# A three-part transformer kernel on eight cores: each engine gets its own step order, twelve gate/up blocks run ahead of the first down block, and the first q and key products use float32

### What does this kernel compute?

```python
def fwht(x):  # normalized Walsh-Hadamard transform over the last dim
    ...
def ffn(x):   # HIDDEN 256, INTER 1024, SCALE 64
    x = fwht(x * SU_ug) / SCALE
    x_up = x @ W_up.T * (Wscale_ug[:INTER] * SCALE)
    x_gate = x @ W_gate.T * (Wscale_ug[INTER:] * SCALE)
    x = silu(x_gate) * x_up
    x = fwht(x * SU_dp) / SCALE
    return x @ W_down.T * (Wscale_dp * SCALE)
def attn(x):  # H 16, DH 128
    q, k, v = (reshape(x @ W.T) for W in (Wq, Wk, Wv))
    scores = clip(q @ k.T / sqrt(DH), -1024, 1024) + alibi_mask   # causal
    return (softmax(scores) @ v) @ Wo.T
x = resid_pre                        # (2, 1024, 256), float32
x = x + 0.5 * ffn(layernorm(x))
x = x + attn(layernorm(x))
x = x + 0.5 * ffn(layernorm(x))
```

### What was edited?

- `SCHEDULE` is replaced by literal lists `PE_STEPS`, `ACT_STEPS`, `DVE_STEPS`, `POOL_STEPS` and `SP_STEPS`; the parts of a gate/up block (`silu`, `hid`, `hid_hi`, `hid_lo`) are steps of their own.
- TensorE does gate/up blocks 0 to 11 and the folding of the down weights ahead of down block 0. Blocks 0 to 3 and 8 to 11 of the gated values are kept in the still unused `value` and `keys` tensors. Blocks 12 to 15 come after the down blocks of group 0, and the down blocks of group 1 run in two token halves among the first items, scores and transposes of attention.
- The gated product is written over the up product in PSUM and split from there; an up bank is free again only when the low part is done (before: when the gated product is).
- The q and a items of quad 0 are plain float32 products on unsplit weights and queries, one in place of three.
- Inputs are laid out on the host so that each load is contiguous by partition; gate and up of one block come in one load; constants come in one load. GpSimd does both parts of the first two gate/up splits. VectorE does all the sums of the down weights; the output scale and the sign move from before them to the folded result and the up scale.
- Four warm-up products become three; the seven filler products after the first FFN go. The attention steps keep their operations, in orders of their own.

```diff
-WARM_UP = 4
+WARM_UP = 3
+UG_LOADS = [(0, 1), (1, 1), (2, 2), (4, 2), (6, 2)]
...
-SCHEDULE = schedule()
+PE_STEPS = [
+    ("warm_up",), ("ln1_turn", 0), ("ln1_turn", 1), ("had1", 0), ("had1", 1), ("up_gate", 0, 0), ("up_gate", 0, 1),
+    ("up_gate", 1), ("up_gate", 2), ("up_gate", 3), ("up_gate", 4), ("ln1_turn", 2), ("up_gate", 5), ("up_gate", 6),
+    ("had1", 2), ("up_gate", 7), ("up_gate", 8), ("up_gate", 9), ("up_gate", 10), ("dn_fold", 0), ("dn_fold", 1),
+    ("up_gate", 11), ("dn_fold", 2), ("dn_fold", 3), ("down", 0, None), ("down", 1, None), ("down", 2, None),
...
+    ("down", 3, None), ("down", 4, None), ("down", 5, None), ("down", 6, None), ("down", 7, None), ("up_gate", 12),
+    ("up_gate", 13), ("up_gate", 14), ("ln2_turn", 0), ("up_gate", 15), ("item", "q", 0, 0, 0),
+    ("item", "q", 0, 1, 0), ("down", 8, 0), ("item", "a", 0, 0, 0), ("item", "a", 0, 1, 0), ("down", 9, 0),
...
+ACT_STEPS = [
+    ("silu_table",), ("ln1_turn", 0), ("ln1_turn", 1), ("had1", 0), ("had1", 1), ("ug_hi", 2), ("silu", 0),
+    ("ug_hi", 3), ("hid_hi", 0), ("silu", 1), ("hid_hi", 1), ("silu", 2), ("ug_hi", 4), ("hid_hi", 2), ("silu", 3),
...
+DVE_STEPS = [
+    ("zeros",), ("ln1_stats", 0), ("ln1_stats", 1), ("ln1_apply", 0), ("consts",), ("ln1_apply", 1), ("ln1_turn", 0),
+    ("ln1_turn", 1), ("had1", 0), ("had1", 1), ("hid", 0), ("ln1_stats", 2), ("hid_lo", 0), ("hid", 1), ("hid_lo", 1),
+    ("ln1_stats", 3), ("hid", 2), ("ln1_apply", 2), ("ln1_apply", 3), ("hid_lo", 2), ("hid", 3), ("dn_sum", 0),
...
+POOL_STEPS = [
+    ("halves",), ("ln1_rstd", 0), ("ln1_rstd", 1), ("ug_hi", 0), ("ug_lo", 0), ("ug_hi", 1), ("ug_lo", 1),
+    ("ug_lo", 2), ("ln1_rstd", 2), ("ug_lo", 3), ("ln1_rstd", 3), ("ug_lo", 4), ("dn_lo", 1), ("weight", "v", 0),
...
     def pe_up_gate(self, e, n, half=None):
...
+        for s, (out_ps, read_by, done) in enumerate(((self.gate_ps, self.silu_done, self.gate_done),
+                                                     (self.up_ps, self.lo_done, self.up_done))):
+            if n >= 2 and half != 1:
+                e.wait_ge(read_by, n - 1)
...
+    def dve_hid(self, e, n):
+
+        j, ps = n % JC, self.up_ps[n % 2][:, 0:self.tokens]
+        e.wait_ge(self.up_done, n + 1)
+        e.wait_ge(self.silu_done, n + 1)
+        self.nc.vector.scalar_tensor_tensor(ps, ps, self.vec[:, VEC_UP + j:VEC_UP + j + 1],
+                                            self.silu[:, n % 2, :], ALU.mult, ALU.mult).then_inc(self.hid_done, 1)
...
+    def dve_hid_lo(self, e, n):
         e.wait_ge(self.hi_done, n + 1)
...
+        self.nc.vector.tensor_tensor(self.slots[n][LO], self.up_ps[n % 2][:, 0:self.tokens],
+                                     self.slots[n][HI].bitcast(F32), ALU.subtract).then_inc(self.lo_done, 1)
...
+        def hidden_places(own):
...
+            early = [in_value(0), in_value(2), in_keys(0, 0), in_keys(1, 0)]
+            late = [in_value(4), in_value(6), in_keys(0, 1), in_keys(1, 1)]
+            return early + own + late + own
...
+                    if quad == 0 and kind == "a":
+                        at = ab % 2 * D + i * P
+                        last = nc.tensor.matmul(cols, raw_weight(*weight)[:, at:at + P],
+                                                raw_q(ab // 2, part)[:, ab % 2, :], start=True, stop=True)
+                        continue
...
+                        if quad == 0:
+                            last = nc.tensor.matmul(cols, raw_weight(*weight)[:, at:at + DH],
+                                                    own_raw[:, c, part * P:(part + 1) * P],
+                                                    start=(c == 0), stop=(c == DC - 1))
+                            continue
...
-            for t in range(TT):
-                sp.dma_start(xs[:, t, :], x_v[:, t, :]).then_inc(x_tile_in[t], 16)
-            for n in range(2):
+            load_x(0, 0, 2)
+            load_x(1, 2, TT)
+            for n in range(3):
                 load_ug(n)
-            sp.dma_start(raw_dn[:, :, :], dn_t.rearrange("(j p) o -> p j o", p=P)).then_inc(dn_in, 16)
...
+            load_x(2, TT, KT)
+            load_ug(3)
+            sp.dma_start(raw_dn[:, :, :].rearrange("p j o -> p (j o)"), dn).then_inc(dn_in, 16)
+            load_ug(4)
...
             def keep_warm(n, products):
 
-                if n == 4:
-                    pe.wait_ge(x1_done, 2 * G)
-                else:
-                    pe.wait_ge(mix_lo, len(MIXES))
+                pe.wait_ge(mix_lo, len(MIXES))
...
+            def fold_scale(k):
+                dve.wait_ge(fold_ps, k + 1)
+                if k == 0:
+                    dve.wait_ge(ws_in, 16)
+                rows = ws_rows[:, :].unsqueeze(1).broadcast_to([P, 2, D])
+                nc.vector.tensor_tensor(fold_view(k), fold_view(k), rows, ALU.mult).then_inc(fold_scaled, 1)
```

More of the change, by code:

```diff
@@ L85, in score_parts @@
     return [(0, first)] + ([(first, width)] if first < width else [])
[L88 to L319, removed]
@@ L331, with steps @@
+def steps(kind, of=PE_STEPS):
+    return [s[1:] for s in of if s[0] == kind]
+ITEMS, WEIGHTS, MIXES = steps("item"), steps("weight", ACT_STEPS), steps("mix")
 TURNS = [(u, n) for (u,) in steps("turn") for n in range(len(turn_parts(u % KT)))]
@@ L333 @@
 FOLDS = steps("dn_fold")
-UG_FIRST = {first // P: n for n, (first, _) in enumerate(UG_CHUNKS) if first < INTER}
+FIRST_WEIGHTS = [("q", 0), ("q", 1), ("k", 0), ("k", 1)]
 EARLY_ITEMS = 12
@@ L341, in item_no, with is_raw, lo_no @@
     return ITEMS.index(item)
+def is_raw(kind, quad):
+    return kind == "q" and quad == 0
+def lo_no(*item):
+    return [i for i in ITEMS if not is_raw(*i[:2])].index(item)
 def through(events, last):
@@ L351, in item_bank_no @@
     n = item_no(*item)
+    if is_raw(*item[:2]) and item[3] == 1:
+        return 2 + item[2]
     if n < EARLY_ITEMS:
@@ L373, in weight_slot @@
     return {"q": pair % 2, "k": 2 + pair % 2, "v": 4, "o": 5}[kind]
+for of in (ACT_STEPS, DVE_STEPS):
+    assert steps("turn", of) == steps("turn") and steps("mix", of) == MIXES
+    assert [i for i in steps("item", of) if not is_raw(*i[:2])] == [i for i in ITEMS if not is_raw(*i[:2])]
+assert steps("weight", POOL_STEPS) == WEIGHTS == steps("weight", SP_STEPS) and steps("item", ACT_STEPS) == ITEMS
 class LayerNorm:
@@ L435, in pe_turn @@
                                                     y[:, t, c * P:(c + 1) * P], ident)
[L436 removed]
+                if part == parts[-1] and signal:
                     last.then_inc(self.turned, 1)
@@ L458, with __init__ @@
 class Ffn:
-    def __init__(self, nc, whole, place, name, tokens, banks, w_ug, w_dn, vec):
+    def __init__(self, nc, whole, place, name, tokens, banks, w_ug, w_dn, vec, slots=None, between=None):
         sb = lambda n, shape, dt=F32: place.enter_context(nc.sbuf_tensor(f"{name}_{n}", shape, dt))
@@ L468, in __init__, with block_before @@
         self.had_ps, self.had_hi, self.had_lo = sem("had_ps"), sem("had_hi"), sem("had_lo")
-        self.silu, self.hid = sb("silu", [P, 2, tokens]), sb("hid", [P, 2, tokens])
-        self.hid_t = sb("hid_t", [P, 4, 2, tokens], F32R)
-        self.gu_done, self.silu_done, self.hid_done = sem("gu_done"), sem("silu_done"), sem("hid_done")
+        if between:
+            between("silu")
+        self.silu = sb("silu", [P, 2, tokens])
+        if between:
+            between("hid_t")
+        self.hid_t = sb("hid_t", [P, LEAD, 2, tokens], F32R)
+        own = [[self.hid_t[:, k, w, :] for w in (HI, LO)] for k in range(LEAD)]
+        self.slots = slots(own) if slots else [own[n % LEAD] for n in range(JC)]
+        self.gate_done, self.up_done = sem("gate_done"), sem("up_done")
+        self.silu_done, self.hid_done = sem("silu_done"), sem("hid_done")
         self.hi_done, self.lo_done, self.down_done = sem("hi_done"), sem("lo_done"), sem("down_done")
         self.half_down_done = sem("half_down_done")
+    def block_before(self, n):
+        same = [m for m in range(n) if self.slots[m] is self.slots[n]]
+        return same[-1] if same else None
     def pe_had(self, e, turn, cols, banks, had, signed, lo_done, in_place):
@@ L504, in pe_up_gate @@
         tokens = slice(0, self.tokens) if half is None else slice(half * per_half, (half + 1) * per_half)
+        for s, (out_ps, read_by, done) in enumerate(((self.gate_ps, self.silu_done, self.gate_done),
+                                                     (self.up_ps, self.lo_done, self.up_done))):
+            if n >= 2 and half != 1:
+                e.wait_ge(read_by, n - 1)
+            for c in range(DC):
+                last = mm3(self.nc, out_ps[n % 2][:, tokens], [self.w_ug[:, w, j, c, s, :] for w in (HI, LO)],
+                           [self.y_t[:, g, w, c, tokens] for w in (HI, LO)], c == 0, c == DC - 1)
+            if half != 0:
+                last.then_inc(done, 1)
@@ L505, in pe_up_gate, with act_silu @@
+    def act_silu(self, e, n):
+        j = n % JC
+        e.wait_ge(self.gate_done, n + 1)
```

(107 more changed lines are left out.)

442 lines of the change are left out of this document (280 added, 162 removed), and 7 rows, old and new, of tables (DVE_STEPS, PE_STEPS).

### What does the profiler show before the change?

One profiled execution on the slowest core, in us unless ns is written; L12 is line 12 of the kernel. 1 busy time (PEld: TensorE's weight loads), 2 busy tenths in 40 slices (PEclk: granted clock), 3 DMA queues, 4 the chain that ended last, 5 costly groups with the idle time before them and its releaser, 6 DMA issues.

```text
span 312.1 us, 4834 instructions; the slowest of 8 cores (307.9 to 312.1 us)
## 1 busy us (share of the span) xinstructions
PE 291.5 (93%) x1824; PEld 258.8 (83%) x1824; DVE 187.4 (60%) x437; ACT 145.0 (46%) x289; POOL 102.8 (33%) x99
## 2 busy tenths in 40 slices
PE   8494799999999999997999999999999999998996
PEld 3383698888888978987988999889987899886896
DVE  4389786435742775776854648638664586316353
ACT  1353444325443437466743646534665265313442
POOL 1499410006160114637225751104547133001000
PEclk9887999999999999997999999999999999999999
DMA  7991006002320000502102330000266000000001
GB/s 155 240 313 41 3 0 271 1 0 73 81 67 2 0 17 10 124 5 87 51 1 67 106 98 2 1 2 26 75 170 235 2 0 2 2 0 0 2 0 36
DMA packets 14183, 18.48 MB, mean 59 GB/s; under 512 B 1104, under 2 KB 13264, under 8 KB 13904
## 3 DMA queue, kind: packets, MB, share of 16 engines
q1 hardware_dynamic: 13584, 17.83, 18.9%
q10 hardware_dynamic: 576, 0.34, 0.6%
HBM read 15.55 MB, written 2.36 MB: 57 GB/s over the span
## 4 chain that ended last, share of the span: by engine, by line
PE 75%; DVE 14%; ACT 4%; DMA 3%; issue 2%; SPq 1%; POOL 1%; POOLq 0%; DVEq 0%
PE bank L69 23%; PE bank L71 22%; PE bank L70 22%; PE bank L903 5%; DMA raw_ug<-in_ug_t 3%; PE bank L483 2%; DVE ffn_hid_t L534 2%; PE bank L1014 1%; DVE ffn_hid L530 1%; DVE p_t L1289 1%; DVE q_abs L658 1%; ACT ffn_hid_t L524 1%; DVE prob L1276 1%; DVE ln_stats L399 1%; POOL ln_rstd L413 1%
## 5 line engine op out<-in xcount | busy, mean ns | idle before, releaser
L838 POOL TENSOR_TENSOR w_split<-w_raw,w_split 128x512 fp32r<-128x512 f32 x32 | 41.3, 1304 | 47.9 <-ACT w_split L1129 47.9
L844 POOL TENSOR_SCALAR prob<-prob,inv_sum 128x128 f32<-128x128 f32 (+7 forms) x32 | 23.9, 747 | 83.8 <-DVE inv_sum L1372 83.7
L69 PE MATMUL bank<-ffn_y_t,w_ug 128*128 128x512 f32 (+1 forms) x100 | 35.8, 358 | 4.4 <-POOL w_ug L816 4.3
L70 PE MATMUL bank<-ffn_y_t,w_ug 128*128 128x512 f32 (+1 forms) x100 | 35.5, 355 | 0.0
L71 PE MATMUL bank<-ffn_y_t,w_ug 128*128 128x512 f32 (+1 forms) x100 | 35.4, 354 | 0.0
L69 PE MATMUL bank<-keys,q_abs 128*128 128x512 f32 (+3 forms) x96 | 33.4, 348 | 0.9 <-DVE minus_max L1276 0.9
L69 PE MATMUL bank<-p_t,value 128*128 128x512 f32 (+1 forms) x96 | 33.4, 348 | 0.6 <-DVE p_t L1289 0.3
L71 PE MATMUL bank<-p_t,value 128*128 128x512 f32 (+1 forms) x96 | 33.3, 347 | 0.0
L70 PE MATMUL bank<-p_t,value 128*128 128x512 f32 (+1 forms) x96 | 33.2, 346 | 0.0
L71 PE MATMUL bank<-keys,q_abs 128*128 128x512 f32 (+3 forms) x96 | 32.9, 342 | 0.0
L70 PE MATMUL bank<-keys,q_abs 128*128 128x512 f32 (+3 forms) x96 | 32.8, 342 | 0.0
(11 more groups left out here) (121 smaller groups left out, 761.4 us busy)
## 6 DMA issues: line engine op xcount, KB each, us to landing
w_raw<-in_wq_t SPq DMA_DIRECT2D x8, 256.0 KB, 3.7
w_raw<-in_wk SPq DMA_DIRECT2D x8, 256.0 KB, 2.9
w_dn_spill<-q_abs SPq DMA_DIRECT2D x1, 2048.0 KB, 6.6
w_raw<-in_wv_t SPq DMA_DIRECT2D x8, 256.0 KB, 3.0
w_raw<-in_wo_t SPq DMA_DIRECT2D x8, 256.0 KB, 2.9
q_abs<-w_dn_spill SPq DMA_DIRECT2D x1, 2048.0 KB, 10.6
raw_ug<-in_ug_t SPq DMA_DIRECT2D x4, 256.0 KB, 10.9
raw_dn<-in_dn_t SPq DMA_DIRECT2D x1, 1024.0 KB, 11.8
```

Source lines behind the costliest of these rows:

```text
L69: nc.tensor.matmul(out, lhs[HI], rhs[HI], start=start, stop=False, **kw)
L70: nc.tensor.matmul(out, lhs[HI], rhs[LO], start=False, stop=False, **kw)
L838: nc.gpsimd.tensor_tensor(split(*a, LO), w_raw[:, n % RAW, :], split(*a, HI).bitcast(F32), ALU.subtract).then_inc(w_lo, 1)
L844: nc.gpsimd.tensor_scalar(row, row, inv_sum[:, u % KT:u % KT + 1], 1.0, ALU.mult, ALU.mult)\
```

### How fast was the old version?

| | |
|---|---|
| time, median of 3 runs | 313.52 us (313.47 to 313.55) |
| span of the profiled execution, slowest core | 312.1 us (cores 307.9 to 312.1 us) |
| TensorE busy | 291.5 us (93%) |
| VectorE busy | 187.4 us (60%) |
| ScalarE busy | 145.0 us (46%) |
| GpSimd busy | 102.8 us (33%) |

### What was expected?

TensorE, busy for 93% of the span, sets the end. Gains of 7.6, 2.3, 3.6 and 1.6 us make 15.1 us, less 2.1 us is 13.0 us net: 300.5 us, range 296.5 to 305.5.

### Faster or slower?

Faster: a run takes 2.7% less time than it did.

| | before | changed |
|---|---|---|
| time, median | 313.5 us | 304.94 us |
| time over time before, 95% interval | | 0.9725 (0.9702 to 0.9747) |
| span of the profiled execution, slowest core | 312.1 us | 302.7 us |
| TensorE busy | 291.5 us | 284.3 us |

The change is worth 8.6 us, and 9.4 us between the two profiled executions. In later sets of executions the cores of a die sometimes ran some 150 us at a granted clock of 0.81; such executions are left out of every comparison, or only cores that were not hit are read.

The account below looks back on a forecast made before the run.

Parts of the forecast that it names:

- The float32 products: First quad of attention: 96 products of 10.8 us become 32 float32 products, 64 records costing 7.2 us; 3.6 us saved.
- 2.3 us from an earlier start: Before block 0: ScalarE turns the transposes before any weight, bringing 2.3 us of the 3.87 us wait.
- the blocks stage: Gate/up blocks and folds: 7.6 us lost; twelve blocks ahead cover VectorE's down sums and splits, nearly all back.
- 1.6 us for the seven filler products: Between attention and the first FFN: seven filler products of 0.23 us each go, 1.6 us saved.
- The deduction of 2.1 us: Taken off for VectorE's down sums beside GpSimd's splits, up banks held longer, and new waits in the attention order.

### Why was the prediction right, and which of its steps missed?

The forecast was 300.5 us with a range of 296.5 to 305.5; 304.94 us came, near the edge. The gain was forecast at 13.0 us and is 8.6 us. Between the two profiled executions it is 9.4 us, and by stages the terms missed by more than the sum: the blocks by 3.0 us, the start by 3.3 us and the float32 and filler terms together by 1.6 us, 7.8 us in all. About 4.2 us came back: the 2.1 us taken off in advance, and 2.1 us that the rest of the kernel gained without a term for it. That the time fell inside the range is in part luck.

**The main cause is what was named: gate/up blocks now cover the preparation of the down weights.** Before, TensorE waited 4.32 us for GpSimd's split of the gate/up weights, which stood behind 8.2 us of GpSimd's work on the down weights, and 1.60 us for the split of the down weights, and worked part of that stage at half clock: 23.1 us for 15.4 us of products. After, VectorE does all the sums, the same stage holds twelve blocks, and it waits 0.15 and 0.17 us. With only four blocks ahead put back into the changed kernel, TensorE waited 8.9 us for VectorE's sums and splits, and the same core took 314.5 us in place of 300.8, about 8 of these 14 us in this stage. No core of that run waited for GpSimd, so the wait of 4.32 us did not need the twelve blocks to go: GpSimd does no sums any more, and the blocks cover what VectorE took over. The two parts of the change need each other; the forecast put all of its 7.6 us down to the blocks. Of the gain over the kernel before, the traces give this stage 4.6 us on the slowest core and 5.6 us in the median of cores.

**The float32 products were right in price.** The forecast took 64 records of 0.113 us for 96 float32r products, 3.6 us less. The sixteen records of the q items run from 85.50 to 87.31 us, 0.113 us each. When half of them were issued twice, which adds as much TensorE time as they save, the time from the first down block to the end grew by 3.0 us in the median of cores.

**Failed: 2.3 us from an earlier start.** The step was that ScalarE, no longer standing behind a gate/up load, would turn the transposes at once. It does: the wait of 3.87 us before the Hadamard products is gone. But the new load of x came later, which the forecast did not look at. Before, x came in four loads of 128 KB by tile, and VectorE started on the second tile at 4.9 us; in the changed kernel it is two loads of 2 KB per partition with the gate/up loads right behind, and VectorE gets the first pair of tiles at 8.36 us. Between 4 and 6 us the DMA engines moved 129 GB/s where they had moved 227. Block 0 started 0.95 us later than before instead of 2.3 us earlier. With x by tile in its old layout the kernel took 301.8 us beside 304.8: this step alone is 3.0 us, the largest piece of what was missing. In the changed kernel with the loads behind x held until x had landed, block 0 started as early (13.1 to 14.8 us). A smaller piece is in the same rows: VectorE's second pair of layer-norm rows took 1.89 us beside a GpSimd split that now stands there, and TensorE waited 1.20 us for it (0.74 and 0.29 us on the slowest core before, though 2.6 and 2.2 us on four of its other cores). It stays with x by tile on five of eight cores, and block 0 then starts at 15.3 us in the median against 17.0 us before: 1.7 of the forecast 2.3 us.

**Mis-sized: the blocks stage, 7.6 us forecast and 4.6 us found.** The sum counted every block at full clock. (It also took 2.1 us for a pair of folds, which is 1.9 to 2.0 us by the spacing of starts; that changes the loss before by 0.3 us.) In the profiled execution the granted clock was 0.50 (1.2 GHz) until about 19.6 us, 1.5 us into the blocks, after an input stage in which TensorE was mostly idle, and 0.81 from 25 to 40 us. The profiled execution of the kernel before had no stretch at 0.81; its low spell within this stage, 0.50 at 28 to 30 us, came after 4.3 us of idleness. The Trainium skill, TensorE: Matmul & The Clock Gate, under "Seeing it yourself", tells of a limiter that takes a die to 13/16 of the clock once three cores of it run dense matmuls; 0.81 is that ratio, and all eight cores are dense here, so the trace agrees with the value. The page has it held while the load lasts; here it ended after 7 us on one die and 15 us on the other under the same load, and in another execution of the same kernel it did not come between 20 and 60 us, and there the traces decide. In this stage 0.81 does not cost its face value: with the clock at 1.00, TensorE ran into a wait of 1.03 us for VectorE, which was late because one of its layer-norm rows took 2.50 us, as long as the GpSimd split beside it, where the three others took 0.40 us. The stage was 42.2 us at full clock and 43.7 us in the profiled execution. Even at full clock it is 1.6 us over its work, 1.0 us of it this wait.

**Failed: 1.6 us for the seven filler products.** They were counted as work on the path. They stood in a wait: the last down block is still followed by layer norm, transposes and copies on ScalarE and VectorE, and the changed kernel waits 2.87 us between 105 and 118 us where the kernel before waited 1.12 us and ran fillers for 1.87 us. By these two timelines their net worth is about 0.1 us; no run put the fillers back, and the order of steps in this stretch changed too.

**The deduction of 2.1 us** for VectorE and for new waits in attention stood for the 1.03 us wait above and, in attention, for nothing that can be seen: from the first q item of the second quad to the end the changed kernel is 2.1 us shorter in the two profiled executions, of which about 1.2 us is a spell at the lower clock in the old one.

### What carries over to other kernels?

When work is moved ahead to cover a preparation, price the cover and also what the cover itself waits for at its start: here a changed input load took back 3 us. Ask which engine the preparation ran on and what stood behind it there. Filler that keeps an engine busy is worth removing only if what it stood in front of is ready; look for the wait that it hides. Give the input that starts the longest chain its own small loads, and hold the big ones a little behind.

### What did the runs show of the hardware?

- A third level of the granted clock, 0.81, came on in the middle of uninterrupted TensorE work at full clock and left again while that work went on: some 15 us on the four cores of one die and 7 us on those of the other in one execution, and none between 20 and 60 us on any of the eight cores in another execution of the same kernel.
- A float32 product of 128 columns costs 0.226 us, twice the 0.113 us of a float32r product of 128 columns, which is itself hardly cheaper than one of 256 columns (0.119 us by the spacing of the items of quad 1 from 119.53 us). The Trainium skill, FP8 and Floating Point Precision, "TensorE Precision Notes", gives true float32 four passes through the array. Counted by columns the rows agree: 128 columns of a 256-column float32r product cost 0.06 us, and the float32 product's 0.226 us is 3.8 times that. The ratio is only two at 128 columns because the float32r product there costs almost as much as one of twice the width.
- VectorE's layer-norm rows of 256 elements took 0.40 us each. Of four such rows issued beside a GpSimd split of 128x1024 (2.51 us), three took 0.40 us and one took 2.50 us. So one row lasted as long as the whole split, and the rows were not slowed evenly.
